# The last feed-forward product in fp32 instead of from two fp16 parts, in an early-fusion transformer kernel

**Profiler page.** The page is one execution under the profiler, slowest core; times in us unless marked ns, Lnnn a source line. Parts: engine busy times, 40 slices in busy tenths (PEclk is TensorE's granted clock), DMA queues, the critical chain, the costliest instruction groups (busy, mean ns, idle before and its releaser), DMA issues.

```text
span 238.6 us, 8633 instructions; the slowest of 8 cores (236.0 to 238.6 us)
## 1 busy us (share of the span) xinstructions
PE 206.7 (87%) x3435; PEld 155.7 (65%) x3435; DVE 178.7 (75%) x606; ACT 160.2 (67%) x557; POOL 84.8 (36%) x161
## 2 busy tenths in 40 slices
PE   3987307997889999999999998999998999999994
PEld 1555204665656677878767777776877767776893
DVE  1557929687867889977899877888887887788543
ACT  2086503367876568887757997877897878767650
POOL 7002119957200246621225821412332412222640
PEclk9997955799999999999999999999999999999999
DMA  6795377140013313001611001100101101100001
GB/s 147 195 291 190 20 158 206 12 125 3 3 27 73 89 27 106 3 23 16 162 13 30 4 22 15 29 20 11 33 16 21 30 3 27 31 21 3 3 22 37
DMA packets 19183, 13.51 MB, mean 57 GB/s; under 512 B 14580, under 2 KB 16309, under 8 KB 19142
## 3 DMA queue, kind: packets, MB, share of 16 engines
q1 hardware_dynamic: 17478, 9.14, 16.1%
q10 hardware_dynamic: 1664, 3.80, 6.5%
HBM read 10.69 MB, written 2.13 MB: 54 GB/s over the span
## 4 chain that ended last, share of the span: by engine, by line
PE 62%; DVE 12%; ACT 9%; DMA 7%; POOL 3%; issue 3%; SPq 1%; DVEq 0%; ACTq 0%; POOLq 0%
PE U L1090 16%; PE Y L1105 14%; PE PRE L1129 6%; DVE U L695 6%; ACT h L862 5%; PE Y L1063 4%; DMA w_st<-W 3%; PE UP L1211 3%; DMA x_dense<-x_two 3%; PE UP L1212 2%; PE PRE L1155 2%; PE POSTS L1230 2%; PE GATE L1211 2%; PE POSTS L1129 2%; PE GATE L1212 2%
## 5 line engine op out<-in xcount | busy, mean ns | idle before, releaser
L862 ACT ACTIVATE h<-U 128x192 f32<-128x192 f32 (+1 forms) x411 | 110.0, 313 | 52.3 <-PE U L1090 50.3
L695 DVE TENSOR_TENSOR U<-h,U 128x192 f32<-128x192 f32 (+1 forms) x411 | 119.3, 334 | 29.9 <-ACT h L862 27.0
L1090 PE MATMUL U<-x_diag,b_st 128*128 128x64 f16 x1096 | 89.4, 196 | 17.3 <-DVE U L695 9.3
L1090 PEld LDWEIGHTS U<-x_diag,b_st 128*128 128x128 f16 x1096 | 63.7, 98 | 42.1 <-DVE U L695 21.4
L1105 PE MATMUL Y<-h,read_st 128*32 128x128 f32 x1096 | 44.5, 281 | 0.0
L1063 PE MATMUL Y<-zeros 128*128 128x128 f16 x203 | 39.8, 222 | 0.0
L1105 PEld LDWEIGHTS Y<-h,read_st 128*32 128x32 f32 x1096 | 26.0, 110 | 3.7
L1014 POOL TENSOR_TENSOR act_lo<-act,act_hi 128x336 f16<-128x336 f32 x18 | 14.9, 826 | 36.7 <-ACT act_hi L930 36.6
L1063 PEld LDWEIGHTS Y<-zeros 128*128 128x128 f16 x203 | 19.7, 97 | 9.3 <-issue 9.3
L1129 PE MATMUL PRE<-tok_w,x_in 128*112 128x256 f32 x72 | 22.3, 409 | 0.0
L1211 PE MATMUL GATE<-fx_hi,gate_w 128*128 128x112 f16 (+1 forms) x120 | 16.8, 211 | 0.0
(11 more groups left out here) (176 smaller groups left out, 326.1 us busy)
## 6 DMA issues: line engine op xcount, KB each, us to landing
x_in<-xT SPq DMA_DIRECT2D x7, 336.0 KB, 4.4
raw<-xtok SPq DMA_DIRECT2D x7, 336.0 KB, 4.6
x_diag<-scan_scr SPq DMA_DIRECT2D x128, 7.0 KB
out<-outs SPq DMA_DIRECT2D x9, 112.0 KB, 2.0
scan_scr<-x_parts SPq DMA_DIRECT2D x8, 112.0 KB, 2.8
w_st<-W SPq DMA_DIRECT2D x3, 256.0 KB, 5.1
gate_w<-w_gate ACTq DMA_DIRECT2D x1, 768.0 KB, 7.4
up_w<-w_up ACTq DMA_DIRECT2D x1, 768.0 KB, 9.8
```

What stands on the lines that cost most here:

```text
L695: dve.tensor_tensor(state_of(p).rearrange("p (l b) -> p l b", b=B), h[:, last % RING, state_cols(p)].rearrange("p (l b) -> p l b", b=B), a ...
L862: sc.activation(h[:, t % RING, state_cols(p)], state_of(p), ACT.Tanh, scale=1.0 / U_SCALE).then_inc(squashed, 1)
L1090: mm = pe.matmul(state_of(p)[:, k * CHUNK * B:(k + 1) * CHUNK * B], b_st[:, c, :], x_diag[s % 2][:, c, :, tb:tb + B], start=False, stop=Tr ...
```

**Timings so far.**

- time, median of 3: 241.34 us (240.95 to 243.85)
- profiled execution: its time: 240.46 us
- its span on the slowest core: 238.6 us (cores 236.0 to 238.6)
- TensorE matmul busy: 206.7 us, 87%
- TensorE weight loads: 155.7 us, 65%
- VectorE: 178.7 us, 75%
- ScalarE: 160.2 us, 67%
- GpSimd: 84.8 us, 36%
- chain that ended last: PE 62%, DVE 12%, ACT 9%, DMA 7%, POOL 3%, issue 3%

**Computes.**

```python
h = tok_ref(x, W, bias, ln1_g, ln1_b, ln2_g, ln2_b)      # patches -> layernorm -> W -> layernorm
h = concatenate([h, txt], axis=1)
h = h + attn_ref(layernorm(h))       # every second token, repeated twice afterwards:
#   x_proj, gate = split(rmsnorm(x) @ w_in.T + b_in)
#   state = tanh(state * A + xt[:, :, None] * Bm)         # 137 steps, state 256 x 64
#   y = state @ Cm.sum(0) + Dv * xt;   out = (y * silu(gate)) @ w_out.T + b_out
h = h + ffn_ref(layernorm(h))
def ffn_ref(x):                      # integer weights of -127 to 127, times 1/127
    gate = x @ wg.T;  up = x @ wu.T                       # 256 -> 768
    return (silu(gate) * up) @ wd.T                       # 768 -> 256, "down" in the kernel
```

**Modification.**

`down` takes `act`, fp32, and the whole fp32 weights: one fp32 matmul for each block in place of two 16-bit ones, in both branches. It waits for the product that writes `act`. The stages `act_hi` and `act_lo`, their tiles and semaphores are gone, also from the tables POST_ONE, POST_NEXT and POST_LAST (with the same edit as in POST_PAIR); no other stage is placed elsewhere.

```diff
@@ -132,17 +132,17 @@
     ("fx_lo", "pool", 16, 0), ("gate", "pe", 26, 0, 0), ("gate", "pe", 27, 0, 1), ("gate", "pe", 28, 0, 2),
     ("up", "pe", 28, 0, 0), ("up", "pe", 28, 0, 1), ("up", "pe", 29, 0, 2), ("silu", "act", 28, 0, 0),
     ("prod", "dve", 31, 0, 0), ("gate", "pe", 32, 0, 3), ("gate", "pe", 34, 0, 4), ("gate", "pe", 36, 0, 5),
-    ("up", "pe", 34, 0, 3), ("up", "pe", 40, 0, 4), ("up", "pe", 40, 0, 5), ("act_hi", "act", 31, 0, 0),
-    ("act_lo", "pool", 31, 0, 0), ("silu", "act", 37, 0, 1), ("prod", "dve", 43, 0, 1), ("act_hi", "act", 43, 0, 1),
-    ("act_lo", "pool", 41, 0, 1), ("down", "pe", 39, 0, 0), ("down", "pe", 40, 0, 1), ("down", "pe", 42, 0, 2),
+    ("up", "pe", 34, 0, 3), ("up", "pe", 40, 0, 4), ("up", "pe", 40, 0, 5), 
+    ("silu", "act", 37, 0, 1), ("prod", "dve", 43, 0, 1), 
+    ("down", "pe", 39, 0, 0), ("down", "pe", 40, 0, 1), ("down", "pe", 42, 0, 2),
     ("down", "pe", 49, 0, 3), ("down", "pe", 51, 0, 4), ("down", "pe", 51, 0, 5), ("out", "dve", 53, 0),
     ("res_stats", "dve", 28, 1, 0), ("res_stats", "dve", 34, 1, 1), ("res_rstd", "pool", 40, 1), ("fx", "act", 46, 1),
     ("fx_turn", "pe", 53, 1), ("fxT", "act", 55, 1), ("fx_hi", "act", 55, 1), ("fx_lo", "pool", 45, 1),
     ("gate", "pe", 59, 1, 0), ("gate", "pe", 62, 1, 1), ("gate", "pe", 64, 1, 2), ("up", "pe", 65, 1, 0),
     ("up", "pe", 66, 1, 1), ("up", "pe", 67, 1, 2), ("silu", "act", 64, 1, 0), ("prod", "dve", 70, 1, 0),
     ("gate", "pe", 69, 1, 3), ("gate", "pe", 70, 1, 4), ("gate", "pe", 70, 1, 5), ("up", "pe", 70, 1, 3),
-    ("up", "pe", 71, 1, 4), ("up", "pe", 73, 1, 5), ("act_hi", "act", 70, 1, 0), ("act_lo", "pool", 66, 1, 0),
-    ("silu", "act", 73, 1, 1), ("prod", "dve", 76, 1, 1), ("act_hi", "act", 76, 1, 1), ("act_lo", "pool", 70, 1, 1),
+    ("up", "pe", 71, 1, 4), ("up", "pe", 73, 1, 5), 
+    ("silu", "act", 73, 1, 1), ("prod", "dve", 76, 1, 1), 
     ("down", "pe", 76, 1, 0), ("down", "pe", 78, 1, 1), ("down", "pe", 80, 1, 2), ("down", "pe", 81, 1, 3),
     ("down", "pe", 82, 1, 4), ("down", "pe", 82, 1, 5), ("out", "dve", 85, 1),
 )
@@ -374,8 +374,6 @@
         act = sb("act", [128, 2, HB * ROWS])
-        act_hi = sb("act_hi", [128, 2, HB * ROWS], FP16)
-        act_lo = sb("act_lo", [128, 2, HB * ROWS], FP16)
@@ -770,12 +765,6 @@
                 n = DB * r
                 dve.wait_ge(fx_hi_done, g + 1)
                 dve.tensor_tensor(fx_lo[:, g % 2, 0:n], home(g)[:, 0:n], fx_hi[:, g % 2, 0:n], ALU.subtract).then_inc(last_fx_lo, 1)
-            if name == "act_lo":
-                n = HALF_K * r
-                at = part * n
-                dve.wait_ge(act_hi_done, 2 * g + part + 1)
-                dve.tensor_tensor(act_lo[:, g % 2, at:at + n], act[:, g % 2, at:at + n], act_hi[:, g % 2, at:at + n], ALU.subtract)\
-                    .then_inc(last_act_lo, 1)
             if name == "prod":
                 k = 2 * g + part
                 dve.wait_ge(fsg_done, k + 1)
@@ -924,11 +913,6 @@
                     sc.wait_ge(act_done, k - 1)
                 n = HALF_K * r
                 sc.activation(fsg[:, part, 0:n], GATE[:, 0:n], ACT.Silu, scale=DEQUANT).then_inc(fsg_done, 1)
-            if name == "act_hi":
-                n = HALF_K * r
-                sc.wait_ge(act_done, 2 * g + part + 1)
-                sc.activation(act_hi[:, g % 2, part * n:part * n + n], act[:, g % 2, part * n:part * n + n], ACT.Copy)\
-                    .then_inc(act_hi_done, 1)
 
 
 
@@ -1007,12 +991,6 @@
                 gp.wait_ge(fx_hi_done, g + 1)
                 n = DB * r
                 gp.tensor_tensor(fx_lo[:, g % 2, 0:n], fxT[:, g % 2, 0:n], fx_hi[:, g % 2, 0:n], ALU.subtract).then_inc(fx_lo_done, 1)
-            if name == "act_lo":
-                n = HALF_K * r
-                at = part * n
-                gp.wait_ge(act_hi_done, 2 * g + part + 1)
-                gp.tensor_tensor(act_lo[:, g % 2, at:at + n], act[:, g % 2, at:at + n], act_hi[:, g % 2, at:at + n], ALU.subtract)\
-                    .then_inc(act_lo_done, 1)
 
 
 
@@ -1217,18 +1195,10 @@
                 if k == 0:
                     pe.wait_ge(fx_hi_done, g + 1)
                     pe.wait_ge(fxT_done, g + 1)
-                if k % HALF_K == 0 and g == GROUPS - 1:
-                    pe.wait_ge(last_act_lo, k // HALF_K + 1)
-                elif k % HALF_K == 0:
-                    pe.wait_ge(act_lo_done, 2 * g + k // HALF_K + 1)
-                o = home(g)[0:r, 0:D]
-                at = slice(k * r, k * r + r)
-                if general:
-                    mm = pe.matmul(o, act[:, m, at], down_w[:, k, :], start=(k == 0), stop=(k == HB - 1), skip_group_check=True)
-                else:
-                    wk = whole_part(down_w[:, k, :])
-                    pe.matmul(o, act_hi[:, m, at], wk, start=(k == 0), stop=False, skip_group_check=True)
-                    mm = pe.matmul(o, act_lo[:, m, at], wk, start=False, stop=(k == HB - 1), skip_group_check=True)
+                if k % HALF_K == 0:
+                    pe.wait_ge(act_done, 2 * g + k // HALF_K + 1)
+                mm = pe.matmul(home(g)[0:r, 0:D], act[:, m, k * r:k * r + r], down_w[:, k, :], start=(k == 0), stop=(k == HB - 1),
+                               skip_group_check=True)
                 if k == HB - 1:
                     mm.then_inc(down_ps, 1)
```

More of the change, by code:

```diff
@@ L156 @@
     ("gate", "pe", 36, 0, 4), ("gate", "pe", 38, 0, 5), ("up", "pe", 36, 0, 3), ("up", "pe", 41, 0, 4),
-    ("up", "pe", 41, 0, 5), ("act_hi", "act", 36, 0, 0), ("act_lo", "pool", 30, 0, 0), ("silu", "act", 39, 0, 1),
-    ("prod", "dve", 44, 0, 1), ("act_hi", "act", 48, 0, 1), ("act_lo", "pool", 46, 0, 1), ("down", "pe", 44, 0, 0),
+    ("up", "pe", 41, 0, 5), ("silu", "act", 39, 0, 1),
+    ("prod", "dve", 44, 0, 1), ("down", "pe", 44, 0, 0),
     ("down", "pe", 46, 0, 1), ("down", "pe", 53, 0, 2), ("down", "pe", 54, 0, 3), ("down", "pe", 54, 0, 4),
@@ L169 @@
     ("gate", "pe", 20, 0, 4), ("gate", "pe", 20, 0, 5), ("up", "pe", 22, 0, 3), ("up", "pe", 27, 0, 4),
-    ("up", "pe", 27, 0, 5), ("act_hi", "act", 52, 0, 0), ("act_lo", "pool", 91, 0, 0), ("silu", "act", 35, 0, 1),
-    ("prod", "dve", 49, 0, 1), ("act_hi", "act", 59, 0, 1), ("act_lo", "pool", 101, 0, 1), ("down", "pe", 41, 0, 0),
+    ("up", "pe", 27, 0, 5), ("silu", "act", 35, 0, 1),
+    ("prod", "dve", 49, 0, 1), ("down", "pe", 41, 0, 0),
     ("down", "pe", 57, 0, 1), ("down", "pe", 62, 0, 2), ("down", "pe", 77, 0, 3), ("down", "pe", 81, 0, 4),
@@ L182 @@
     ("gate", "pe", 30, 0, 4), ("gate", "pe", 43, 0, 5), ("up", "pe", 43, 0, 3), ("up", "pe", 47, 0, 4),
-    ("up", "pe", 48, 0, 5), ("act_hi", "act", 75, 0, 0), ("act_lo", "dve", 46, 0, 0), ("silu", "act", 102, 0, 1),
-    ("prod", "dve", 41, 0, 1), ("act_hi", "act", 135, 0, 1), ("act_lo", "dve", 85, 0, 1), ("down", "pe", 75, 0, 0),
+    ("up", "pe", 48, 0, 5), ("silu", "act", 102, 0, 1),
+    ("prod", "dve", 41, 0, 1), ("down", "pe", 75, 0, 0),
     ("down", "pe", 84, 0, 1), ("down", "pe", 85, 0, 2), ("down", "pe", 99, 0, 3), ("down", "pe", 111, 0, 4),
@@ L485, in build @@
         act_done = sem("act_done")
-        act_hi_done = sem("act_hi_done")
-        act_lo_done = sem("act_lo_done")
         down_ps = sem("down_ps")
@@ L490, in build @@
         last_fx_lo = sem("last_fx_lo")
-        last_act_lo = sem("last_act_lo")
         out_done = sem("out_done")
```

**Effect.** The kernel now needs 3.7% more time.

| | before | changed |
|---|---|---|
| time, median of 3 | 241.34 us (240.95 to 243.85) | 252.04 us (250.48 to 263.37) |
| ratio | | 1.037 (95% interval 1.023 to 1.051): slower |
| profiled execution: its time | 240.46 us | 250.48 us |
| its span on the slowest core | 238.6 us | 248.7 us |
| span, median of the 8 cores | 237.9 us | 247.9 us |

What follows compares the result with a forecast made beforehand. The prediction took TensorE's in-order queue to bound the kernel where the change acts. It added 4.2 us behind the scan and 5 us inside, less 1.5 us for removed splits: 7.7 us on 241.3, so 249.0 us, range 245.0 to 254.0 us.

Steps and rivals of the forecast that it cites:

- TensorE's queue decides, because the feed-forward matmuls stand between the drives of the scan in program order: In the scan: feed-forward matmuls stand between the small products on TensorE, so whatever grows there delays the scan's drives.
- A block grows by 0.27 us: Last product on TensorE: each block goes from 0.22 us to about 0.50 us; 60 blocks make 16 us of TensorE time.
- The 18 blocks behind the scan cost 4.2 us: After the scan, TensorE nearly always busy: 18 x 0.27 = 4.9 us, less about 0.7 us, gives 4.2 us.
- The 0.7 us counted for shorter waits: Behind the scan: shorter waits for the two split parts give back about 0.7 us of the 4.9 us.
- A little under half of the growth in the scan passes, 5 us: Inside the scan: 42 blocks add 11.3 us, part fills idle time between drives, and 5 us lengthens the kernel.
- two steps with four blocks were as long as two steps without: In the scan: sign that part of the growth fills idle time, though TensorE was busy 2.27 of 2.30 us.
- The removed copies and subtractions give back 1 to 2 us, since a copy can hold up a tanh: ScalarE copies and GpSimd subtractions, 20 halves: removal saves 1 to 2 us, entered in the sum as 1.5 us.
- The rival that the scan is held by its round trip and hides the blocks: VectorE, TensorE, ScalarE round trip bounds the scan; 42 blocks cost about nothing, only the end pays: about 243.5 us; within 2%: 0.15.

**Why the time fell into the range, and which of its terms were wrong.**

**The cause.** The last product became slower on TensorE, and TensorE works its queue in order. One fp32 matmul of 256 columns holds it for 0.43 to 0.50 us, the pair of 16-bit matmuls that it replaced for 0.23 to 0.25 us. With the fp32 matmul alone, the splits still running, the kernel took 252.5 us against 241.0, as the changed kernel's 252.0 against 241.3. With the splits alone removed and two 16-bit matmuls for a block (both from the upper half of the activations), it took 239.7 us. With four such matmuls for a block, as long in the queue as one fp32, 251.1 us. So the time in the queue is what counts, and neither the fewer stages elsewhere nor the type of the data.

The Trainium skill ("FP8 and Floating Point Precision", section "TensorE Precision Notes") says that a true fp32 product is "4 passes through PE array". The traces agree: six fp32 matmuls in a row took 2.60 us, twenty-four 16-bit ones of the same columns 2.74 us, six pairs 1.38 us.

**TensorE's queue decides, because the feed-forward matmuls stand between the drives of the scan in program order: right.** The scan's loss, 8.33 us, lies in the 25 steps that hold blocks of the last product; the other steps behind the first four differ by 0.1 us in sum. Behind three blocks of 1.36 us in a row, eight drives were seen to start 0.43 us after the last input that they need was there.

**A block grows by 0.27 us: nearly right where it stands alone, too much in rows of blocks.** The neighbour that it was sized by, the fp32 product of the attention output, has 0.50 us between drives, and so has a block; the pair it replaced takes 0.25 us there, so it grows by 0.25 us. The 0.55 us that were read from four records of that product in 1.10 us hold a start behind a wait for GpSimd; their matmuls start 0.215 us apart, 0.43 us for one product. Blocks that follow each other take 0.43 to 0.45 us as well, against 0.23 us for a pair, so they grow by 0.20 to 0.22 us.

**The 18 blocks behind the scan cost 4.2 us: mis-sized.** From the last transpose to the last output the end grew from 12.82 to 16.17 us, 3.35 us, or 0.19 us a block; against the kernel without the splits and with 16-bit matmuls (12.44 us) it is 3.7 us. That they all lie on the path was right: TensorE was busy 11.91 of 12.38 us there before, 15.41 of 15.75 us after. The 0.7 us counted for shorter waits was too much as well: with 16-bit matmuls the removed splits shorten this stretch by 0.4 us, with fp32 matmuls by under 0.1 us. That a queue this full gains nothing from earlier inputs is the likely reason; no run separates it.

**A little under half of the growth in the scan passes, 5 us: wrong, and this is the step that failed.** The 42 blocks cost 8.33 us, 0.20 us each, about three quarters of the 11.3 us that they were taken to grow. Of what they did grow it is more: by the starts of the matmuls, 27 that stand alone grew by 0.25 us and 15 in rows of two or three by 0.22 to 0.23 us, some 10 us by this estimate, so about four fifths passed. The reason given was that two steps with four blocks were as long as two steps without, so that idle time between drives takes up the growth. But in those very steps TensorE was busy for 2.27 of 2.30 us, and steps without blocks a little ahead of them were as full, with products of `gate` and `up` (columns: stretch, us, then busy us and instructions of TensorE, its weight loads, VectorE, ScalarE and GpSimd):

```profile
200.35:205.00 4.65, 4.65 (x110) 4.06 (x109) 3.69 (x13) 3.85 (x15) 0.74 (x1) 1.00 0.12 16
```

The row was read as a sign of room when it showed how little was left. With four fp32 blocks the stretch took 3.02 us in place of 2.33, so 0.69 of their 0.91 us passed; the other 0.22 us had been TensorE's wait for the input of the last drives, which the busy share does not show. Elsewhere three single blocks cost nothing, each with 0.17 to 0.35 us of idle time right behind it in the queue before the change. So idle time does take up growth, as the prediction had it, but little of it stood behind these blocks.

**The removed copies and subtractions give back 1 to 2 us, since a copy can hold up a tanh: the reason is wrong, the amount stays open.** Without them and with 16-bit matmuls no step with blocks changed, and the fp32 kernel has the same steps with and without them. They took 7 us off ScalarE's busy time and 15 us off GpSimd's, off the path. Yet the kernel without them and with 16-bit matmuls took 239.7 us against 241.0, clear of noise (ratio 0.993, 0.989 to 0.997), and with fp32 matmuls the times were 250.5 and 252.0 us without them and 251.8 to 253.3 us with them, too close to tell. Of the 1.2 us with 16-bit matmuls 0.4 us is the end; most of the rest lies in the first four steps, ahead of any feed-forward work. These vary between runs of the same code up to there (0.25 to 0.83 us shorter than before in the runs without the splits), and no run ties that to the splits.

**The sum.** 5 + 4.2 - 1.5 = 7.7 us was forecast. By the medians of the cores the profiled executions show 8.33 us in the scan's steps with blocks, 3.35 us in the end, about nothing for the splits, and 1.3 us less in the start, the first four steps, the other steps and behind the last output: 10.4 us, with 10.0 us between the median spans and 10.7 us between the measured medians. The term of the scan was 3.3 us too small, the 1.5 us for the splits were not found in the steps or, with fp32, in the end, and the term of the end was 0.85 us too large. The 1.3 us of the other stretches, for which the forecast had no term, hid as much of the misses, and that was luck. The range, up to 254.0 us, held what is left, about 3 us.

**The rival that the scan is held by its round trip and hides the blocks: refuted.** With fp32 in the scan alone and 16-bit matmuls behind it, where by this rival the blocks cost nothing, the kernel took 247.8 us, 8.1 us more than with 16-bit matmuls throughout (239.7).

**What to carry to other kernels.**

Compare the forms of a matmul by the time that each moves the next one on the chain, not by the number of instructions: here one fp32 instruction cost as much as four 16-bit ones, and splitting its operand on engines that were off the path was cheaper by about 11 us. When work in an in-order queue grows between the links of a recurrence, look in that very stretch for how busy the queue already is: if it is full, count most of the growth (here about four fifths), even when the work that fills it now costs nothing, and look at what the work behind it waits for to see what is hidden. Removing work from engines that the chain hardly names can give back next to nothing: here 22 us of busy time less changed no step of the scan, and the time fell by about 1.2 us, most of which no run ties to it.

**What the runs showed of the hardware.**

Weight loads of the kernel before, by shape (xcount, busy us, mean ns):

```profile
L1212 PEld LDWEIGHTS UP<-fx_lo,up_w 128*128 128x128 bf16 x120 | 11.6, 98 | 0.0
...
L1231 PEld LDWEIGHTS POSTS<-down_w,act_lo 128*112 128x112 f16 x48 | 6.3, 131 | 0.0
```

A 16-bit load of 112 columns takes 131 ns, longer than one of 128 columns with 98 ns, and an fp32 load of 112 columns, that of the changed kernel, 177 ns. The Trainium skill ("TensorE: Matmul & The Clock Gate", section "Weight-path perf modes — Fast Weight Load (FWL) and DoubleRow") says that the fast load is on when there are 128 weights and the type is not fp32; the trace agrees, as the 16-bit load of 128 is the shortest of the three. The length of the loads did not set the time here: with four 16-bit matmuls for a block the loads sum to 4 x 130 = 520 ns, the two of fp32 to 354 ns, and yet three blocks took 1.39 and 1.36 us.
